# Dense stages of a graph network on one core: loops written out with constant waits, first-layer weights as row tiles of 32 or 64 rows

## The chip, the core and the metric

The kernel runs on one core of one Trainium2 chip. The metric is the device time of one execution in microseconds (us). A core has a matrix engine (PE, whose weight loads are listed as PEld), a vector engine (DVE), a scalar engine (ACT), a general engine (POOL) and a queue that issues transfers (SP). Each works through its own instructions in order, and they wait for each other on semaphores. PE writes only to PSUM, which the other engines read.

## The reference

12,500 nodes with 64 features and 212,500 edges pass through two residual layers. Cut to what matters here:

```python
def gcn(h, W, b):
    m = (h @ W)[src] * norm[:, None]
    return jax.ops.segment_sum(m, dst, num_segments=N) + b
h_nuc = elu(gcn(X[:, :32], W_nuc, b_nuc))          # 32 -> 128
h_surf = elu(gcn(X[:, 32:], W_surf, b_surf))       # 32 -> 128
x = layernorm(x + softmax(gcn(concat(h_nuc, h_surf), W_fuse, b_fuse)))
y = mlp3(x[source], WM1, WM2, WM3)                 # 64 -> 128 -> 128 -> 64
z = jax.ops.segment_sum(y, destination, num_segments=N)
x = layernorm(x + mlp3(concat(x, z), WU1, WU2, WU3))   # 128 -> 128 -> 128 -> 64
```

## The kernel before

Three sums over the edges take most of the time. Between and behind them stand three dense stages, and these are what is changed: `gcn_dense` (behind the first sum), `mlp("_m")` (behind the second) and `mlp("_u")` with `last` set (at the very end). Everything in them is float32.

The nodes lie in 98 blocks of 128. A dense stage takes them in 14 units of 7 blocks (UNITS, UB), 896 columns (UN). `stagger` sets the order of the work: an engine has a list of bodies, each with a lag k, and in step s it runs each body for unit s - k, in the list's order. The first steps and the last ones are written out; the steps between them, two to an iteration, are a hardware loop (`Fori`). In the loop a wait's value depends on the unit, so it is worked out in a register, and so are the addresses of the unit. `wait_apart` is a form of wait for that. In `gcn_dense` the loop covers steps 6 to 13, in `mlp("_m")` too, in `mlp("_u")` steps 8 to 13.

In `gcn_dense` POOL scales a unit (`scale`). On PE the list is `fuse` with lag 4, `turn` with lag 0, `hide` with lag 1. `turn` (L1576) transposes pairs of blocks, 64 features each, so that rows 0 to 63 of `agg_t` hold the features of the even blocks (h = 0, 512 columns) and rows 64 to 127 those of the odd ones (h = 1, 384 columns). `hide` (L1586) multiplies with the first-layer weights: for m = 0 (nuc, 32 features) and m = 1 (surf, the other 32), and for both h, a matmul over all 128 rows; the weights `w_gcn[:, h, m]` are zero but for the 32 rows that belong to (h, m). So of four matmuls each uses a quarter of its rows. `fuse` (L1595) multiplies with the second-layer weights: 7 blocks by 2 halves, 64 columns each. ACT copies the transposed unit (`copy`, L1607), applies the exponential (`exp`, L1620) and adds the bias (`linear`, L1613, from `ps_h` to `lin`), in this order, with lags 1, 3, 2. DVE makes the ELU (`elu`, L1552, lag 3), takes the result out (`leave`, L1558 and L1563, lag 4) and takes the negative part (`negative`, L1546, lag 2). `ps_h` has one buffer: `hide` of a unit waits, half by half, until `linear` of the unit before has read it (`lin_made`). `negative` writes the buffer that `fuse` two units earlier reads, so it waits for that (`fused`).

In `mlp` PE's list is `third` (L1709, lag 4), `turn` (L1692, lag 0), `second` (L1642, lag 2), `first` (lag 1). In `mlp("_m")` `first` is `stacked_layer` (L1648): two matmuls over 128 rows, with weights `wm1[:, h]` that are zero but for 64 rows. In `mlp("_u")` the first layer has 128 real rows. There DVE has the most bodies: `relu` (L1760), `normed` (L1792, L1793), `leave` (L1769 to L1779) and `variance` (L1785, L1786), the reason being the layer norm at the end; SP stores each finished unit.

Of the kernel before, what the change touches and what calls it, by code (L numbers as in the profile page):

```python
# [35 lines left out]
P = 128  # L36
NODES = 12500
EDGES = 212500
F = 64
H = 128  # L40
# [41 lines left out]
UB = 7  # L82
# [94 lines left out]
def build(nc, a, out):  # L177
    with ExitStack() as ctx:
# [1331 lines left out]
        def gcn_dense():  # L1510

            with nc.psum_tensor("ps_t", [P, 2, EVEN * P], F32) as ps_t, \
# [7 lines left out]
                scaled, turned, copied, hidden = sem("d_scaled"), sem("d_turned"), sem("d_copied"), sem("d_hidden")  # L1520
# [3 lines left out]
                with nc.Block() as block:  # L1524
                    @block.gpsimd
                    def _(pool):
                        def scale(u, c):
                            wait_past(pool, turned, u - 1)
                            nc.gpsimd.tensor_tensor(agg[c][:, 0:UB, :], Hf[:, bass.ds(UB * u, UB), :],  # L1529
                                                    over(dinv[:, bass.ds(UB * u, UB)]),  # L1530
                                                    ALU.mult).then_inc(scaled, 1)

                        stagger(pool, [(0, scale)], UNITS)

                    @block.vector
                    def _(dve):
# [31 lines left out]
                        stagger(dve, [(3, elu), (4, leave), (2, negative)], UNITS)  # L1568

                    @block.tensor  # L1570
                    def _(pe):
                        def turn(u, c):

                            wait_apart(pe, (scaled, u + 1), *([(copied, u - 1)] if not isinstance(u, int) or u > 1 else []))
                            for k in range(EVEN):
                                mm = nc.tensor.transpose(  # L1576
                                    ps_t[:, c, P * k:P * k + P],
                                    agg[c][:, 2 * k:2 * k + 2, :].rearrange("p j f -> p (j f)"), ident[:, :])
                            mm.then_inc(turned, 1)

                        def hide(u, c):
                            pe.wait_ge(copied, u + 1)
                            for m in range(2):
                                wait_past(pe, lin_made, 2 * u - 1 + m)
                                for h, n in enumerate((EVEN, UB - EVEN)):
                                    mm = nc.tensor.matmul(ps_h[:, m, h, 0:n * P], w_gcn[:, h, m * H:(m + 1) * H],  # L1586
                                                          agg_t[c][:, 0:n * P], start=True, stop=True)
                                mm.then_inc(hidden, 1)
# [11 lines left out]
                        stagger(pe, [(4, fuse), (0, turn), (1, hide)], UNITS)  # L1600

                    @block.scalar
                    def _(act):
                        def copy(u, c):
                            act.wait_ge(turned, u + 1)
                            wait_past(act, hidden, 2 * u - 2)
# [15 lines left out]
                        stagger(act, [(1, copy), (3, exp), (2, linear)], UNITS)  # L1622

        def mlp(tag, width, w1, w2, w3, hb, b3, last):


            with nc.psum_tensor("ps_t" + tag, [P, 2, 512], F32) as ps_t, \
# [3 lines left out]
                slots, cols = (UB, UN) if last else (2 * EVEN, EVEN * P)  # L1631
                bufs = [share((P, slots, width), (P, cols), (P, UN), (P, UN), (P, UB, F), (P, 4, UB),
# [37 lines left out]
                with nc.Block() as block:  # L1670
                    @block.gpsimd
                    def _(pool):
# [8 lines left out]
                        stagger(pool, [(0, take if last else keep)], UNITS)  # L1681

                    @block.tensor
                    def _(pe):
                        def turn(u, c):

                            wait_apart(pe, (taken, u + 1), *([(taken_x, u + 1)] if last else []),
                                       *([(copied, u)] if not isinstance(u, int) or u else []))
# [6 lines left out]
                        def first(u, c):  # L1695
                            pe.wait_ge(copied, u + 1)
                            wait_past(pe, one_act, u)
                            (layer if last else stacked_layer)(ps_1, w1, into_t[c]).then_inc(one, 1)
# [16 lines left out]
                        stagger(pe, [(4, third), (0, turn), (2, second), (1, first)], UNITS)  # L1715

                    @block.scalar
                    def _(act):
                        def copy(u, c):
                            act.wait_ge(turned, u + 1)  # L1720
                            wait_past(act, one, u - 1)
                            nc.scalar.activation(into_t[c], whole(ps_t, cols), ACT.Copy).then_inc(copied, 1)  # L1722

                        def relu(u, c):
                            act.wait_ge(one, u + 1)
# [19 lines left out]
                        stagger(act, [(0, take_x), (1, copy), (2, relu), (6, root), (5, square)] if last else  # L1745
# [3 lines left out]
                    def _(dve):  # L1749
# [46 lines left out]
                        if last:  # L1796
                            stagger(dve, [(3, relu), (6, normed), (4, leave), (5, variance)], UNITS)
                        else:
# [8 lines left out]
                            stagger(dve, [(0, norm), (3, relu), (4, leave)], UNITS)  # L1807

                    if last:
# [3 lines left out]
                        def _(sp):  # L1813
                            def store(u, blocks):
                                wait_apart(sp, (finished, u + 1))
# [3 lines left out]
                            store(0, UB)  # L1819
                            with sp.Fori(1, UNITS - 1) as u:  # L1820
# [78 lines left out]
```

## Time and profile before

| | us |
|---|---|
| median of 3 runs | 2167.35 (2162.83 to 2170.91) |
| the profiled execution | 2169.61 |
| its span | 2167.7 |
| of it `gcn_dense` | 872.9 to 977.9 |
| of it `mlp("_m")` | 1499.8 to 1577.8 |
| of it `mlp("_u")` | 2068.7 to 2165.8 |

The profiled execution is 2.3 us above the median; 1.9 us of its time lie outside the span. The times of rows are counted from the span's start. A timeline row gives the start, the time taken, the engine, the line, what is written and read, how many instructions are merged into it, and in brackets how long the engine had been idle and who ended that. The ends of matmuls are modelled: when the next matmul starts tells better how long the engine's slot was than the row's own duration does. A float32 product appears as two MATMUL instructions and two weight loads.

### The profile page before, as it was taken

How to read it: one execution, taken by the hardware profiler on the slowest of the kernel's cores; microseconds unless marked ns; L12 is line 12 of the kernel's file. 1: busy time of each engine (PE TensorE's matmuls, PEld its weight loads, DVE VectorE, ACT ScalarE, POOL GpSimd, SP SyncE). 2: the span in 40 equal slices, each digit the busy share in tenths (PEclk: the TensorE clock that was granted, in tenths of full speed). 3: DMA queues.
4: the chain of work that ended last, by engine and by line, in shares of the span. 5: the costliest groups of instructions: out<-in, count | busy, mean ns of one | idle time of the engine just before them, and what ended most of it. 6: DMA issues, size and time to landing. Idle time of an engine off the chain costs nothing. (4 is left out here: it accounts for less than half of the span.)

```text
span 2167.7 us, 42804 instructions
## 1 busy us (share of the span) xinstructions
PE 1917.6 (88%) x17527; PEld 1685.9 (78%) x17527; DVE 1201.5 (55%) x2258; ACT 923.8 (43%) x1916; POOL 1204.5 (56%) x1007
## 2 busy tenths in 40 slices
PE   0149999999999999997999999995979999999997
PEld 0138888888888888686898989893668999999964
DVE  6789999999999996562334343435520010101058
ACT  6559999999999997551000000001310000000043
POOL 3257887788778661201766666661007666666610
PEclk9999999999999999988999999997999999999998
DMA  4334545444545544008677777750086777777502
GB/s 124 89 131 188 197 192 195 193 192 193 199 192 195 196 192 183 1 0 360 248 297 283 292 283 293 296 215 3 0 344 236 305 300 294 306 297 289 198 14 46
DMA packets 70772, 436.26 MB, mean 201 GB/s; under 512 B 32195, under 2 KB 36280, under 8 KB 55480
## 3 DMA queue, kind: packets, MB, share of 16 engines
q1 hardware_dynamic: 35992, 387.08, 45.4%
q0 software_dynamic: 31568, 36.89, 6.5%
q10 hardware_dynamic: 3024, 9.64, 1.1%
q8 instruction: 136, 2.23, 0.4%
q14 instruction: 52, 0.43, 0.1%
HBM read 292.25 MB, written 141.28 MB: 200 GB/s over the span
## 5 line engine op out<-in xcount | busy, mean ns | idle before, releaser
L903 POOL DMA_INDIRECT rows<-table_dram,row_idx x924 | 1136.3, 1230 | 601.8 <-issue 236.0
L1304 PE MATMUL ps_sum<-region,HL 128*128 128x256 fp8e4 x7840 | 903.2, 274 | 5.0 <-DVE HL L789 5.0
L1304 PEld LDWEIGHTS ps_sum<-region,HL 128*128 128x128 f16 x7840 | 766.4, 99 | 94.9 <-DVE HL L789 5.2
L1156 ACT ACTIVATE region<-ps_cnt 128x392 uint16<-128x392 f32 x1280 | 615.6, 515 | 67.3 <-PE ps_cnt L1194 55.4
L1173 PE MATMUL ps_out<-region,HL 128*128 128x256 fp8e4 x3920 | 641.5, 273 | 1.4 <-ACT sums_t L1110 1.4
L1194 PE MATMUL ps_cnt<-hot_k,hot_l 128*128 128x196 bf16 x2560 | 574.1, 250 | 51.8 <-DVE hot_k L1056 51.1
L1173 PEld LDWEIGHTS ps_out<-region,HL 128*128 128x128 f16 x3920 | 364.3, 98 | 30.3 <-issue 1.9
L1331 ACT ACTIVATE sums_t<-ps_sum 128x256 f32<-128x256 f32 x80 | 30.7, 383 | 790.9 <-PE ps_sum L1304 746.6
L911 DVE TENSOR_TENSOR hot_g<-rel,iota_k 128x512 f16<-128x512 f16 x231 | 97.2, 423 | 448.2 <-PE ps_g L941 447.0
L1194 PEld LDWEIGHTS ps_cnt<-hot_k,hot_l 128*128 128x128 bf16 x2560 | 252.9, 99 | 81.7 <-ACT region L1156 50.7
L1056 DVE TENSOR_TENSOR hot_k<-hot_b,weight 128x1600 bf16<-128x1600 bf16 x320 | 301.5, 982 | 0.0
L1044 DVE TENSOR_TENSOR hot_b<-block,iota_k 128x800 bf16<-128x800 f16 x320 | 181.6, 568 | 58.9 <-ACT weight L1135 58.9
L1067 DVE TENSOR_TENSOR hot_l<-soft,iota_k 128x2048 bf16<-128x2048 f16 x160 | 194.6, 1216 | 0.0
L941 PE MATMUL ps_g<-hot_g,rows 128*128 128x128 f16 (+7 forms) x1116 | 95.0, 212 | 10.8 <-DVE hot_g L911 10.8
L949 PE MATMUL ps_node<-merge,sums_t 128*128 128x64 f32 x588 | 84.6, 270 | 8.5 <-ACT sums_t L1331 7.4
L817 DVE COPY Hf<-ps_node 128x128 f32<-128x128 f32 x49 | 14.3, 292 | 136.3 <-PE ps_node L949 136.3
L941 PEld LDWEIGHTS ps_g<-hot_g,rows 128*128 128x128 f16 x1116 | 76.3, 98 | 16.6 <-issue 12.2
L949 PEld LDWEIGHTS ps_node<-merge,sums_t 128*128 128x128 f32 x588 | 78.3, 196 | 11.0 <-ACT sums_t L1331 8.0
L840 DVE TENSOR_TENSOR soft<-Hf,ps_node 128x128 f32<-128x128 f32 x49 | 14.1, 287 | 128.2 <-PE ps_node L949 127.8
L830 ACT ACTIVATE soft<-soft 128x128 f32<-128x128 f32 x49 | 15.2, 309 | 133.8 <-DVE soft L846 133.8
L1529 POOL TENSOR_TENSOR region<-Hf,dinv 128x448 f32 (+1 forms) x14 | 13.7, 983 | 99.5 <-PE ps_t L1576 52.8
L1595 PEld LDWEIGHTS ps_f<-w_fuse,region 128*128 128x128 f32 x392 | 51.5, 212 | 5.1 <-issue 1.9
(191 smaller groups left out, 1288.8 us busy)
## 6 DMA issues: line engine op xcount, KB each, us to landing
region<-counts_dram SPq DMA_DIRECT2D x78, 3136.0 KB, 10.7
counts_dram<-region SPq DMA_DIRECT2D x40, 3136.0 KB, 10.7
rows<-table_dram,row_idx POOLq DMA_INDIRECT x924
table_dram<-HL ACTq DMA_DIRECT2D x21, 448.0 KB, 15.2
out_dram<-X SPq DMA_DIRECT2D x13, 224.0 KB
region<-row_first_in SPq DMA_DIRECT2D x1, 832.0 KB, 4.4
region<-edge_rows_in,row_of POOLq DMA_INDIRECT x25, 3.7
region<-edge_rows_in SPq DMA_DIRECT2D x1, 309.0 KB
```

Source lines behind the costliest of these rows:

```text
L903: nc.gpsimd.indirect_dma_start(out=rows[:, TB * k + i, :], out_offset=None, in_=self.table, in_offset=bass.IndirectOffsetOnAxis(ap=row_idx ...
L911: nc.vector.tensor_tensor(hot_g[:, n % self.HOTS, :, :].rearrange("p t (s q) -> p t s q", q=WIDE), rel_4[:, TB * n:TB * n + TB, :].unsquee ...
L941: mm = nc.tensor.matmul(self.bank(b)[:, lo - BANK * b:up - BANK * b], rows[:, TB * k + i, :], hot_g[:, n % self.HOTS, i, lo - at:up - at], ...
L949: mm = nc.tensor.matmul(to[:, F * c:F * c + F], sums_t[:, P * c:P * c + P], merge[:, :], start=True, stop=True)
L1044: nc.vector.tensor_tensor(hot_b[:, at, :, :].rearrange("p w (s q) -> p w s q", q=WIDE), block_4[:, b, PART * part:PART * part + PART, :].u ...
L1056: nc.vector.tensor_tensor(hot_k[:, part_slot(j, part), :, :, :].rearrange("p w d (s q) -> p w d s q", q=WIDE), hot_b[:, part % (BATCH // P ...
L1067: nc.vector.tensor_tensor(hot_l[:, n % 2, :, :].rearrange("p w (s q) -> p w s q", q=WIDE), lo_4[:, b, own, :].unsqueeze(2).broadcast_to((P ...
L1156: nc.scalar.activation(duo_out(buffer(j), d), duo_in(d), ACT.Copy).then_inc(evicted, 1)
L1173: mm = nc.tensor.matmul(ps_out[:, 0:DP], HL[:, h, :], counts8[buffer(j)][:, h, :], start=h == 0, stop=h == NB - 1, skip_group_check=True)
L1194: mm = nc.tensor.matmul(ps_cnt[:, d % RING, k % DUO, 0:KEYS], hot_l[:, k // BATCH % 2, k % BATCH, :], hot_k[:, part_slot(j, k // PART), k ...
L1304: mm = nc.tensor.matmul(ps_sum[:, t % 2, 0:DP], HL[:, h, :], counts8[t % 3][:, h, :], start=h == 0, stop=h == NB - 1)
L1595: mm = nc.tensor.matmul(ps_f[:, F * k:F * k + F], neg[c][:, m, place(k):place(k) + P], w_fuse[:, m, :], start=m == 0, stop=m == 1)
```

## The change

`stagger` loses the loop: all steps are written out, every wait has a constant and every address is fixed. `wait_apart` goes from these stages. SP's stores are written out as well.

In `hide` the four matmuls no longer run over 128 rows: each takes only the 32 rows `own` of the weights and of `agg_t` that are not zero, so the four stand on rows 0 to 31, 64 to 95, 32 to 63 and 96 to 127, each with its own PSUM bank as before. In `stacked_layer` the two matmuls take rows 0 to 63 and 64 to 127. Each of these matmuls now raises a semaphore itself (`hidden[m]` twice a unit, `one` twice a unit), and the waits on them count so. The wait of `hide` for `linear` of the unit before stands once ahead of its first matmul, for both halves, where before each half waited for its own.

```diff
-def stagger(eng, stages, count):
+def stagger(stages, count):
     depth = max(k for k, _ in stages)
-    early = (depth + 3) // 2 * 2
-    def step(s, odd, low, high):
+    for s in range(count + depth):
         for k, body in stages:
-            if low <= k <= high:
-                body(s - k, (odd - k) % 2)
-    for s in range(early):
-        step(s, s % 2, 0, s)
-    with eng.Fori(early // 2, count // 2) as i:
-        for odd in range(2):
-            step(2 * i + odd, odd, 0, depth)
-    for s in range(count, count + depth):
-        step(s, s % 2, s - count + 1, depth)
+            if 0 <= s - k < count:
+                body(s - k, (s - k) % 2)
...
                         def hide(u, c):
                             pe.wait_ge(copied, u + 1)
+                            wait_past(pe, lin_made, 2 * u)
                             for m in range(2):
-                                wait_past(pe, lin_made, 2 * u - 1 + m)
                                 for h, n in enumerate((EVEN, UB - EVEN)):
-                                    mm = nc.tensor.matmul(ps_h[:, m, h, 0:n * P], w_gcn[:, h, m * H:(m + 1) * H],
-                                                          agg_t[c][:, 0:n * P], start=True, stop=True)
-                                mm.then_inc(hidden, 1)
+                                    own = slice(F * h + F // 2 * m, F * h + F // 2 * m + F // 2)
+                                    nc.tensor.matmul(ps_h[:, m, h, 0:n * P], w_gcn[own, h, m * H:(m + 1) * H],
+                                                     agg_t[c][own, 0:n * P], start=True, stop=True) \
+                                        .then_inc(hidden[m], 1)
...
                             for m in range(2):
-                                act.wait_ge(hidden, 2 * u + m + 1)
+                                act.wait_ge(hidden[m], 2 * u + 2)
...
-                def stacked_layer(ps, w, src):
+                def stacked_layer(ps, w, src, done):
                     for h, n in enumerate((EVEN, UB - EVEN)):
-                        mm = nc.tensor.matmul(ps[:, h, 0:n * P], w[:, h, :], src[:, 0:n * P], start=True, stop=True)
-                    return mm
+                        own = slice(F * h, F * h + F)
+                        nc.tensor.matmul(ps[:, h, 0:n * P], w[own, h, :], src[own, 0:n * P], start=True,
+                                         stop=True).then_inc(done, 1)
```

On PE in `gcn_dense`, the second half of a loop iteration stood so (ISA, REGISTER_ALU and COMPARE_AND_BRANCH are the loop's own instructions; sizes are those of what is written):

```order
L1595 MATMUL ps_f<-w_fuse,region 128x64 x13
L128 REGISTER_ALU
L1576 MATMUL ps_t<-ident,region 128x128 [waits d_copied,d_scaled]
L1576 MATMUL ps_t<-ident,region 128x128 x3
L137 ISA [waits d_copied]
L1586 MATMUL ps_h<-region,w_gcn 128x512 [waits lin_made]
L1586 MATMUL ps_h<-region,w_gcn 128x384
L1586 MATMUL ps_h<-region,w_gcn 128x512 [waits lin_made]
L1586 MATMUL ps_h<-region,w_gcn 128x384
L117 REGISTER_ALU
L117 COMPARE_AND_BRANCH
L1595 MATMUL ps_f<-w_fuse,region 128x64 [waits fused_out,elu_made]
```

and a step of the changed kernel stands so:

```order
L1588 MATMUL ps_f<-w_fuse,region 128x64 x13
L1567 MATMUL ps_t<-ident,region 128x128 [waits d_copied,d_scaled]
L1567 MATMUL ps_t<-ident,region 128x128 x3
L1579 MATMUL ps_h<-region,w_gcn 128x512 [waits lin_made,d_copied]
L1579 MATMUL ps_h<-region,w_gcn 128x384
L1579 MATMUL ps_h<-region,w_gcn 128x512
L1579 MATMUL ps_h<-region,w_gcn 128x384
L1588 MATMUL ps_f<-w_fuse,region 128x64 [waits fused_out,elu_made]
```

The matmuls keep their order; the wait on `lin_made` ahead of the third has moved ahead of the first, and the register work is gone.

On DVE in `mlp("_u")`, a step in the loop before (from `relu` on, `_u` marks the stage):

```order
L137 REGISTER_ALU [waits m_two_u]
L1760 TENSOR_SCALAR region<-ps_u,b_hid 128x896 [waits m_three_u]
L1791 REGISTER_ALU
L1792 RECIPROCAL region<-region 128x7 [waits l_std_made]
L1793 ISA [waits l_step_r]
L1793 TENSOR_TENSOR X<-X,region 128x448
L1765 REGISTER_ALU
L1769 TENSOR_TENSOR region<-ps_u,b_u 128x448 [waits l_finished,m_three_u]
L1777 ISA [waits m_biased_u]
L1777 TENSOR_TENSOR region<-region,X 128x448
L100 ISA
L1778 TENSOR_REDUCE region<-region 128x7 [waits l_step]
```

and the same step of the changed kernel:

```order
L1761 TENSOR_SCALAR region<-ps_u,b_hid 128x896 [waits m_three_u,m_two_u]
L1793 RECIPROCAL region<-region 128x7 [waits l_std_made]
L1794 TENSOR_TENSOR X<-X,region 128x448 [waits l_step_r]
L1770 TENSOR_TENSOR region<-ps_u,b_u 128x448 [waits l_finished,m_three_u]
L1778 TENSOR_TENSOR region<-region,X 128x448 [waits m_biased_u]
L1779 TENSOR_REDUCE region<-region 128x7 [waits l_step]
```

Nothing of the work on data has moved; the six register instructions between are gone.

## Rows read from the trace of the kernel before

**Rows 1.** The three stages: length, busy us of PE, PEld, DVE, ACT, POOL, granted clock

```profile
872.90:977.90 105.00, 100.00 (x560) 77.10 (x560) 63.57 (x84) 59.82 (x71) 12.68 (x13) 0.91 0.00 0
1499.80:1577.80 78.00, 72.90 (x364) 50.11 (x364) 40.96 (x56) 22.24 (x28) 8.14 (x14) 0.96 0.00 1
2068.70:2165.80 97.10, 81.05 (x406) 56.90 (x406) 71.47 (x126) 41.59 (x69) 7.75 (x13) 0.90 0.14 31
```

**Rows 2.** PE's timeline in `gcn_dense`, one unit in the middle and the next turn

```profile
917.16 0.61 PE L1576 MATMUL ps_t<-ident,region 128*128 128x128 f32 x4
917.60 3.17 PE L1586 MATMUL ps_h<-region,w_gcn 128*128 128x512 f32 x8
920.61 3.23 PE L1595 MATMUL ps_f<-w_fuse,region 128*128 128x64 f32 x28
923.68 0.60 PE L1576 MATMUL ps_t<-ident,region 128*128 128x128 f32 x4
```

**Rows 3.** Group of fuse's matmuls in 890 to 955 us: count, busy us, mean ns

```profile
L1595 PE MATMUL ps_f<-w_fuse,region 128*128 128x64 f32 x280 | 32.5, 273 | 0.0
```

**Rows 4.** DVE's timeline in the same unit, leave and the negative part

```profile
917.58 0.62 DVE L1558 TENSOR_TENSOR Hf<-ps_f,dinv 128x448 f32 x1 [1.53 <-PE ps_f L1595]
...
918.88 1.15 DVE L1546 TENSOR_SCALAR region<-region 128x896 f32<-128x896 f32 x2
```

**Rows 5.** ACT's timeline in the same unit, and linear at the stage's start

```profile
883.78 1.89 ACT L1613 ACTIVATE region<-ps_h,b_gcn 128x896 f32<-128x896 f32 x2
...
919.53 1.79 ACT L1620 ACTIVATE region<-region 128x896 f32<-128x896 f32 x2 [1.04 <-DVE region L1546]
921.23 1.89 ACT L1613 ACTIVATE region<-ps_h,b_gcn 128x896 f32<-128x896 f32 x2
```

**Rows 6.** PE's timeline in `gcn_dense`, its start and its end

```profile
884.91 3.25 PE L1586 MATMUL ps_h<-region,w_gcn 128*128 128x512 f32 x8 [1.79 <-ACT region L1613]
888.00 3.23 PE L1595 MATMUL ps_f<-w_fuse,region 128*128 128x64 f32 x28
...
953.23 3.23 PE L1595 MATMUL ps_f<-w_fuse,region 128*128 128x64 f32 x28
...
963.40 6.20 PE L1595 MATMUL ps_f<-w_fuse,region 128*128 128x64 f32 x28 [0.81 <-DVE Hf L1558]
```

**Rows 7.** Stretches for PE alone: length, busy us (instructions), granted clock

```profile
874.60:878.00 3.40, 3.40 (x6) 0.50 0.00 0
878.00:882.50 4.50, 4.50 (x16) 1.00 0.00 0
...
970.40:976.60 6.20, 6.18 (x28) 0.50 0.00 0
```

**Rows 8.** PE's timeline in `mlp("_m")`, one unit in the middle

```profile
1521.84 1.67 PE L1642 MATMUL ps_m<-region,wm 128*128 128x512 f32 x4
1523.34 1.67 PE L1648 MATMUL ps_m<-region,wm 128*128 128x512 f32 x4
1524.85 1.67 PE L1709 MATMUL ps_m<-wm,region 128*128 128x64 f32 x14
1526.35 0.61 PE L1692 MATMUL ps_t_m<-ident,region 128*128 128x128 f32 x4
```

**Rows 9.** DVE's timeline in `mlp("_u")`, relu of three steps

```profile
2106.53 1.15 DVE L1760 TENSOR_SCALAR region<-ps_u,b_hid 128x896 f32<-128x896 f32 x1
...
2141.21 1.15 DVE L1760 TENSOR_SCALAR region<-ps_u,b_hid 128x896 f32<-128x896 f32 x1
2146.48 1.15 DVE L1760 TENSOR_SCALAR region<-ps_u,b_hid 128x896 f32<-128x896 f32 x1
```

**Rows 10.** PE's timeline in `mlp("_u")`, two turns and a wait late in the loop

```profile
2086.33 0.93 PE L1692 MATMUL ps_t_u<-ident,region 128*128 128x128 f32 x7
...
2091.62 0.94 PE L1692 MATMUL ps_t_u<-ident,region 128*128 128x128 f32 x7
...
2131.13 3.27 PE L1642 MATMUL ps_u<-region,wu 128*128 128x512 f32 x8 [0.54 <-DVE region L1760]
```

More of the change, by code:

```diff
@@ L1519, in gcn_dense @@
                 padded = sem("padded")
-                scaled, turned, copied, hidden = sem("d_scaled"), sem("d_turned"), sem("d_copied"), sem("d_hidden")
+                scaled, turned, copied = sem("d_scaled"), sem("d_turned"), sem("d_copied")
+                hidden = [sem(f"d_hidden{m}") for m in range(2)]
                 neg_made, exp_made, lin_made = sem("neg_made"), sem("exp_made"), sem("lin_made")
@@ L1566, in leave @@
                                 apply_absolute_value=True)
-                        stagger(dve, [(3, elu), (4, leave), (2, negative)], UNITS)
+                        stagger([(3, elu), (4, leave), (2, negative)], UNITS)
                     @block.tensor
@@ L1599, in _ @@
                         pe.wait_ge(padded, 2)
-                        stagger(pe, [(4, fuse), (0, turn), (1, hide)], UNITS)
+                        stagger([(4, fuse), (0, turn), (1, hide)], UNITS)
                     @block.scalar
@@ L1605, in copy @@
                             act.wait_ge(turned, u + 1)
-                            wait_past(act, hidden, 2 * u - 2)
+                            for m in range(2):
+                                wait_past(act, hidden[m], 2 * u - 2)
                             nc.scalar.activation(agg_t[c], ps_t[:, c, :], ACT.Copy).then_inc(copied, 1)
@@ L1631, in mlp @@
                 slots, cols = (UB, UN) if last else (2 * EVEN, EVEN * P)
+                ones_a_unit = 1 if last else 2
                 bufs = [share((P, slots, width), (P, cols), (P, UN), (P, UN), (P, UB, F), (P, 4, UB),
@@ L1679, in keep @@
                             nc.gpsimd.tensor_copy(unit(X, u), into[c][:, 0:UB, :]).then_inc(kept, 1)
-                        stagger(pool, [(0, take if last else keep)], UNITS)
+                        stagger([(0, take if last else keep)], UNITS)
                     @block.tensor
@@ L1685, in turn @@
                         def turn(u, c):
-                            wait_apart(pe, (taken, u + 1), *([(taken_x, u + 1)] if last else []),
-                                       *([(copied, u)] if not isinstance(u, int) or u else []))
+                            pe.wait_ge(taken, u + 1)
+                            if last:
+                                pe.wait_ge(taken_x, u + 1)
+                            wait_past(pe, copied, u)
                             for k in range(UB if last else EVEN):
@@ L1697, in first @@
                             wait_past(pe, one_act, u)
-                            (layer if last else stacked_layer)(ps_1, w1, into_t[c]).then_inc(one, 1)
+                            if last:
+                                layer(ps_1, w1, into_t[c]).then_inc(one, 1)
+                            else:
+                                stacked_layer(ps_1, w1, into_t[c], one)
                         def second(u, c):
@@ L1714, in _ @@
                             pe.wait_ge(padded, 2)
-                        stagger(pe, [(4, third), (0, turn), (2, second), (1, first)], UNITS)
+                        stagger([(4, third), (0, turn), (2, second), (1, first)], UNITS)
                     @block.scalar
@@ L1744, in _ @@
                             nc.scalar.activation(stat[:, 2, :], stat[:, 0, :], ACT.Sqrt).then_inc(std_made, 1)
-                        stagger(act, [(0, take_x), (1, copy), (2, relu), (6, root), (5, square)] if last else
+                        stagger([(0, take_x), (1, copy), (2, relu), (6, root), (5, square)] if last else
                                 [(1, copy), (2, relu)], UNITS)
@@ L1814, in store @@
                             def store(u, blocks):
-                                wait_apart(sp, (finished, u + 1))
+                                sp.wait_ge(finished, u + 1)
                                 sp.dma_start(full[:, bass.ds(UB * u, blocks), :],
                                              X[:, bass.ds(UB * u, blocks), :]).then_inc(stored, 16)
-                            store(0, UB)
-                            with sp.Fori(1, UNITS - 1) as u:
+                            for u in range(UNITS - 1):
                                 store(u, UB)
```

15 lines of the change are left out of this document (8 added, 7 removed).

## The prediction

> **What bounds the kernel now.** I read the stretches by stage first, then PE's timeline in one unit, then the other engines in the same unit. Outside the three dense stages no instruction changes, so the whole difference has to come from them. In `gcn_dense` PE is busy 100.0 of 105.0 us, DVE 63.6, ACT 59.8 [rows 1]. In the middle PE never waits: `turn` takes a slot of 0.44 us (917.16 to 917.60), `hide` 3.01, `fuse` 3.07, together 6.52 a unit [rows 2]. Loop steps and written-out steps have this same period: from `fuse` of unit 0 at 888.00 to that of unit 10 at 953.23 are ten periods of 6.52 [rows 6]. So here the register work of the loop is hidden behind PE, and only a shorter `hide` can gain. In `mlp("_m")` it is the same picture: `second`, `first` and `third` have slots of 1.50 each, `turn` 0.44 to 0.45, 4.95 a unit [rows 8]. In `mlp("_u")` PE is at 5.29 a unit early (2086.33 to 2091.62), but late in the loop it waits for DVE's `relu` [rows 10]. DVE's steps there last 34.68 us for six (2106.53 to 2141.21), 5.78 each, while the first written-out step behind the loop takes 5.27 [rows 9].
>
> **The row tiles in `hide`.** A float32 product is two instructions; their columns are 2 x (2 x 512 + 2 x 384) = 3584 in 3.01 us, 0.84 ns a column, so 0.43 us for an instruction with 512 and 0.32 for one with 384 [rows 2]. Call the four products A (512), B (384), C (512), D (384), on four different sets of 32 rows. The second instruction of a product uses the same rows as its first, so it has to follow; PE takes instructions in order, so what can overlap is the second of one product with the first of the next. A's first runs to 0.43; A's second beside B's first, which ends at 0.75; B's second beside C's first, to 1.18; C's second beside D's first, to 1.50 for D's; D's second to 1.82. So `hide` comes to 1.8 us, not to a quarter of 3.01. No row of this trace shows two matmuls side by side. The bounds are 3.01 (no overlap) and 0.86 (all four side by side, two instructions of 512 in a row); I take 1.81, which needs nothing but order and separate rows.
>
> A change between full height and row tiles, twice a unit, has no row either. It may cost nothing, or PE may have to run empty: a `fuse` matmul lasts 273 ns [rows 3] in a slot of 3.07 / 28 = 110 ns, so running empty costs up to 0.16 us each time. I take half, 0.16 a unit for both: `hide` 1.97 us. The Trainium skill has a rule against this change, in the page "TensorEngine Tiling (Array Packing)", section "Key Properties": changing the tiling mode drains the engine. If that drain is the whole 0.16 each time, the sum below has 28 x 0.08 = 2.2 us less gain, 2153.9; no row here shows it.
>
> **What is late next in `gcn_dense`.** PE alone would need 0.44 + 3.07 + 1.97 = 5.48 a unit. But there is a ring. `fuse` of a unit issues its last at 917.16 [rows 2]; `leave` follows at 917.58, `negative` at 918.88 [rows 4], `exp` at 919.53, `linear` from 921.23 to 923.12 [rows 5]: 5.96 us. From `linear` to `hide` add 0.14 (its first half, 0.99 of the 1.89 from 883.78, ends at 884.77 [rows 5]; `hide` starts at 884.91 [rows 6]). Then come `hide` and the `fuse` two units later. The ring thus gives two units in 5.96 + 0.14 + 1.97 + 3.07 = 11.14 us, 5.57 each. Before it did not bind: 9.17 + 3.01 = 12.2 at most, against 13.04 of PE. So the unit goes from 6.52 to 5.57, and the gain is cut a little by the ring. The moved wait is part of it: `hide` now waits for both halves of `linear`, and its four matmuls and the next `fuse` queue behind that.
>
> The sum: ten periods x 0.95 = 9.5 us; the last `hide` ahead of unit 11's `fuse` another 1.0. The two last `fuse` at half clock, 6.2 us each [rows 6, 7], hang on DVE's `leave` and stay. At the start `hide` of unit 2 waits for the whole `linear` of unit 1: 883.78 + 1.89 + 0.14 = 885.81 instead of 884.91, and `fuse` of unit 0 then starts at 885.81 + 1.97 = 887.78 instead of 888.00 [rows 5, 6], 0.2 gained. Against it: PE's pause there, 1.79 us before [rows 6], grows by about 1 us ahead of both second and third `hide`. At the very start the clock was at 1.2 GHz for 3.4 us, behind a pause, and came back in the dense `hide` [rows 7]. I count one more such fall: 3.4 us at half speed do 1.7 us less work. `gcn_dense`: -9.5 - 1.0 - 0.2 + 1.7 = **-9.0 us**.
>
> **`mlp("_m")`.** `first` becomes A (512), B (384): 0.43 for A's first, then A's second beside B's first (to 0.75), B's second to 1.07. Slot 1.50 [rows 8] to 1.07, plus 0.16 for the changes: 0.27 x 14 units = **-3.8 us**. Bounds: +4.6 (no overlap and 0.33 for changes) to -9.0 (0.86, free changes). Nothing else is late there: over the stage DVE is busy 41.0 us and ACT 22.2 against PE's 72.9 [rows 1], and PE's `second` stays full height.
>
> **`mlp("_u")`.** No matmul changes. The six loop steps lose their register work; DVE falls from 5.78 to its written-out 5.27, where PE's 5.29 takes over: 6 x 0.49 = **-2.9 us** [rows 9, 10]. Bounds 0 (if the longer steps came from elsewhere) and -3.1. SP's and POOL's register work is off the path: SP only stores what DVE has finished. Written-out code is longer to load; the written-out steps before show no such stall (5.27 against 5.78).
>
> **The sum.** -9.0 - 3.8 - 2.9 = -15.7. On the profiled execution's 2169.61 that is 2153.9; this execution lies 2.3 above the median 2167.35, so for the median I forecast 2151.7.
>
> **The rivals.**
>
> *No overlap.* The tiles run one after another, and only the costs remain. For it: in every row of this trace one matmul's slot follows the other's. Against it: they share no rows and no PSUM bank. Then `gcn_dense` stays PE-bound and loses 0.9 at the start (the later `hide`), the changes cost 28 x 0.16 = 4.5, `mlp("_u")` still gives 2.9: +2.5, 2169.9, with 2165 to 2175 for free or full changes.
>
> *All side by side.* `hide` 0.86 + 0.16 = 1.02: ring 9.17 + 1.02 = 10.19 for two units, 5.10 each: ten periods x 1.42, 1.4 at the end, 1.2 at the start, less 1.7 of clock, 15.1; `mlp("_m")` 14 x (1.50 - 1.02) = 6.7; with 2.9 that is -24.7, 2142.7. Against it stands the order of two instructions on the same rows. The Trainium skill, page "TensorE: Matmul & The Clock Gate", section "Measured speedup vs the span model", gives 3.07 times for four row tiles with 512 columns; by it 3.01 us would become an estimated 0.98, near this case. No run here shows it.
>
> *The clock stays low (slower).* Late in `gcn_dense` the clock fell although PE paused only 0.81 us [rows 6], and it stayed at 1.2 GHz through two whole `fuse`, 6.2 us each [rows 6, 7], with PE busy without a gap in each: `fuse`, whose matmuls stream 64 columns to a weight load, does not bring it back. What brought it back at 878 was the dense `hide` over full height [rows 7]. If a `hide` of quarter-height tiles, also shorter, no longer does, then once fallen the clock stays down: 2 x (3.07 + 0.44 + 1.97) = 10.96 a unit against 6.52, 4.44 x 11 = +48.8, less 6.7 of the two other stages: 2209.5. It decides from three units on: one at half clock costs 10.96 - 5.57 = 5.39, so three eat up the 15.7. For it: the start now has the longer pauses, so a fall is likely. Against it: the tiles follow each other without a gap and `turn` stands beside them. In `mlp("_m")` the full-height `second` guards against it.
>
> *Some falls.* The clock comes back, but one or two units more run at half: 2157 to 2163.
>
> **How the numbers follow.** My forecast (2145 to 2159, by free or full changes, with or without the clock's fall) 0.53; all side by side 0.08; no overlap 0.18; some falls 0.06; the clock stays low 0.15. About 0.5% is what a measurement of this kernel can tell from no change, here 10.8 us: under 2156.5 is faster, over 2178.2 slower. Faster: 0.53 less 0.03 at its upper end, plus 0.08, 0.58. Within: 0.03 + 0.18 + 0.06 = 0.27. Slower: 0.15. The range must leave out no more than 0.2; it runs from the best case's better end, 2140, to the upper end of no overlap, 2175, and leaves out the low clock.
>
> **What would show it.** In the profile after: PE's slot from `hide` to `fuse` near 1.8 to 2.0 us, with the starts of the next product's first instruction beside the former's second; `fuse` to `fuse` 5.5 to 5.6 us, and PE waiting for `linear` ahead of `hide`; `first` in `mlp("_m")` near 1.07 to 1.25; `relu` to `relu` at 5.3 throughout `mlp("_u")`. A slot of 3.0 shows no overlap; 0.9 to 1.0 all side by side; `fuse` slots of 6.2 in the middle of `gcn_dense` with a granted clock of 0.50 show the low clock. I am wrong above all if one of the last three appears.

## The result, and the profile after

The changed kernel takes 2151.19 us in the median of 19 runs, against 2166.43 for the kernel before in 19 runs beside it: a ratio of 0.9945, interval 0.9927 to 0.9963. The forecast was 2151.7. The number is right, but two terms behind it are not: the row tiles shorten `hide` by 1.94 us where the forecast allowed 1.04, and the clock takes that back, in some runs wholly. The 19 runs lie between 2144.22 and 2168.43, those of before between 2162.15 and 2170.91.

The profiled execution of the changed kernel is one of its longest, 2167.48 us, with a mean granted clock of 0.958. A later execution of the same code (called e10 below) took 2147.14. I read both, because the difference between them is the main finding. The first fence is the stages by windows in the changed kernel, cut with the same margins as [rows 1]: stretch, length, busy us of PE, PEld, DVE, ACT and POOL, then the granted clock.

```profile
873.70:983.50 109.80, 102.35 (x560) 80.86 (x560) 65.79 (x84) 59.50 (x71) 12.81 (x13) 0.64 0.00 1
1503.25:1579.05 75.80, 71.35 (x364) 43.20 (x364) 41.31 (x56) 22.35 (x28) 8.12 (x14) 0.93 0.00 1
2070.00:2163.80 93.80, 79.99 (x406) 56.83 (x406) 70.58 (x126) 41.04 (x69) 7.81 (x13) 0.90 0.14 33
```

The same three stages in e10:

```profile
873.60:965.20 91.60, 82.81 (x560) 65.48 (x560) 63.37 (x84) 59.26 (x71) 12.85 (x13) 0.80 0.00 1
1486.70:1561.10 74.40, 69.99 (x364) 43.06 (x364) 41.28 (x56) 22.34 (x28) 8.11 (x14) 0.94 0.00 1
2050.20:2143.50 93.30, 79.47 (x406) 56.71 (x406) 70.56 (x126) 40.98 (x69) 7.78 (x13) 0.90 0.14 33
```

Against 105.0, 78.0 and 97.1 [rows 1], `gcn_dense` is 4.8 us longer in the one execution and 13.4 shorter in the other. `mlp("_m")` gains 2.2 and 3.6, `mlp("_u")` 3.3 and 3.8. So of the 20.3 us between the two executions of one program 18.2 lie in `gcn_dense`. Its granted clock is 0.64 in the one, 0.80 in the other, and was 0.91 before.

**A unit at 2.4 GHz.** PE's timeline late in `gcn_dense` of the profiled execution (start, duration, and in brackets the wait ahead):

```profile
951.23 3.34 PE L1588 MATMUL ps_f<-w_fuse,region 128*128 128x64 f32 x28
954.41 0.61 PE L1567 MATMUL ps_t<-ident,region 128*128 128x128 f32 x4
955.00 1.13 PE L1579 MATMUL ps_h<-region,w_gcn 32*128 32x512 f32 x8
956.07 3.34 PE L1588 MATMUL ps_f<-w_fuse,region 128*128 128x64 f32 x28
...
960.19 1.13 PE L1579 MATMUL ps_h<-region,w_gcn 32*128 32x512 f32 x8 [0.34 <-ACT region L1607]
961.25 3.34 PE L1588 MATMUL ps_f<-w_fuse,region 128*128 128x64 f32 x28
```

The slot of `hide` (955.00 to 956.07) is 1.07 us where it was 3.01 [rows 2] and where the forecast had 1.97. From `fuse` to `fuse` two units later (951.23 to 961.25) it is 10.02, 5.01 a unit. Every second `hide` waits for `linear` (L1607), so the ring binds, as forecast. Its links are here: DVE's negative part, ACT's `exp` and `linear` ahead of the `hide` at 960.19.

```profile
955.80 1.15 DVE L1536 TENSOR_SCALAR region<-region 128x896 f32<-128x896 f32 x2
```

```profile
956.46 1.79 ACT L1614 ACTIVATE region<-region 128x896 f32<-128x896 f32 x2 [0.81 <-DVE region L1536]
958.16 1.89 ACT L1607 ACTIVATE region<-ps_h,b_gcn 128x896 f32<-128x896 f32 x2
```

`linear` ends at 958.16 + 1.89 = 960.05, and `hide` follows 0.14 later, the forecast's figure.

How the tiles lie beside each other is seen in four short stretches of that `hide`, for its matmuls alone. The count in brackets is how many instructions run in the stretch:

```profile
954.99:955.03 0.04, 0.03 (x4) 1.00 0.00 0
955.03:955.43 0.40, 0.40 (x4) 1.00 0.00 0
955.43:955.56 0.13, 0.13 (x8) 1.00 0.00 0
955.56:956.07 0.51, 0.51 (x8) 1.00 0.00 0
```

Four instructions start within 0.04 us, one of each product, and nothing starts for 0.4 us. Then four more start within 0.13 us, the second ones. (The ends of matmuls are modelled, so the first four still count in the later stretches.) The four products run side by side, each with its own second instruction behind its first: this is the rival "all side by side", which had 0.86 and the changes.

**A unit at 1.2 GHz.** The same timeline earlier in the same execution:

```profile
912.27 2.08 PE L1579 MATMUL ps_h<-region,w_gcn 32*128 32x512 f32 x8
914.28 6.24 PE L1588 MATMUL ps_f<-w_fuse,region 128*128 128x64 f32 x28
920.31 1.06 PE L1567 MATMUL ps_t<-ident,region 128*128 128x128 f32 x4
921.30 2.08 PE L1579 MATMUL ps_h<-region,w_gcn 32*128 32x512 f32 x8
```

The unit takes 9.03 us (912.27 to 921.30), with every slot at about twice its length and no wait in it. The low clock ends inside a tiled `hide`, the ninth of the stage:

```profile
939.37 1.83 PE L1579 MATMUL ps_h<-region,w_gcn 32*128 32x512 f32 x8
```

Its slot is 1.75 us (to the next `fuse` at 941.12), and that `fuse` runs at full speed. The granted clock by stretch, PE alone:

```profile
875.90:940.80 64.90, 61.57 (x272) 0.50 0.00 1
940.80:971.50 30.70, 28.64 (x240) 1.00 0.01 1
971.50:982.90 11.40, 9.96 (x47) 0.50 0.00 0
```

Before, PE's clock was at 0.50 for 3.4 us at the start and came back in the first `hide` of full height [rows 7]. Now it stays there for 65 us more, through six `fuse`.

**The other stages.** One unit of `mlp("_m")`:

```profile
1539.70 1.67 PE L1637 MATMUL ps_m<-region,wm 128*128 128x512 f32 x4
1541.30 1.12 PE L1644 MATMUL ps_m<-region,wm 64*128 64x512 f32 x4
1542.36 1.77 PE L1710 MATMUL ps_m<-wm,region 128*128 128x64 f32 x14
1543.97 0.61 PE L1690 MATMUL ps_t_m<-ident,region 128*128 128x128 f32 x4
1544.41 1.67 PE L1637 MATMUL ps_m<-region,wm 128*128 128x512 f32 x4
```

`first` (L1644) has a slot of 1.06, but `second` ahead of it grew from 1.50 to 1.60 and `third` behind it from 1.50 to 1.61 [rows 8]. Those two are the changes between full height and row tiles as the neighbours show them, 0.10 and 0.11. The unit went from 4.95 to 4.71 (1539.70 to 1544.41). The two products of `first` run side by side here too: both have started within the first 0.05 us (the matmuls of L1644 alone):

```profile
1541.28:1541.33 0.05, 0.03 (x2) 1.00 0.00 0
```

Two instructions of 512 columns in a row are 0.86, so 0.2 of the slot of 1.06 comes on top. In `mlp("_u")` PE's turns are 5.29 apart late in the stage too, and the wait for DVE's `relu` that stood there is gone [rows 10]:

```profile
2129.97 0.93 PE L1690 MATMUL ps_t_u<-ident,region 128*128 128x128 f32 x7
2130.74 3.17 PE L1637 MATMUL ps_u<-region,wu 128*128 128x512 f32 x8
...
2135.26 0.93 PE L1690 MATMUL ps_t_u<-ident,region 128*128 128x128 f32 x7
```

### The profile page after: what moved, and what is told of

It reads as the page before. It is cut to its first block and busy times, and to the rows that moved or that the text cites. A ratio compares the mean times of both kernels' runs of the same rounds, so it can differ in the third digit from the quotient of the medians.

```text
span 2165.7 us, 42301 instructions
## 1 busy us (share of the span) xinstructions
PE 1919.4 (89%) x17527; PEld 1684.5 (78%) x17527; DVE 1201.2 (55%) x2258; ACT 922.9 (43%) x1916; POOL 1247.1 (58%) x1007
## 5 line engine op out<-in xcount | busy, mean ns | idle before, releaser
L892 POOL DMA_INDIRECT rows<-table_dram,row_idx x924 | 1178.7, 1276 | 565.2 <-issue 241.8
L1588 PEld LDWEIGHTS ps_f<-w_fuse,region 128*128 128x128 f32 x392 | 66.4, 267 | 15.9 <-issue 14.9
L1588 PE MATMUL ps_f<-w_fuse,region 128*128 128x64 f32 x392 | 68.7, 356 | 1.6 <-DVE Hf L1548 1.6
```

The lines of the kernel that those rows point to most:

```text
L892: nc.gpsimd.indirect_dma_start(out=rows[:, TB * k + i, :], out_offset=None, in_=self.table, in_offset=bass.IndirectOffsetOnAxis(ap=row_idx ...
L1588: mm = nc.tensor.matmul(ps_f[:, F * k:F * k + F], neg[c][:, m, place(k):place(k) + P], w_fuse[:, m, :], start=m == 0, stop=m == 1)
```

## The experiments

Theory A: the row tiles overlap fully, and the low clock that they leave in the first units of `gcn_dense` makes the scatter of the runs. Theory B: the scatter comes from elsewhere, first taken to be the written-out code, later the tiled units themselves, at any place in the stage.

**e1_loops: the loops alone.** Everything of the change but the tiles: full height in both stages, and the wait for `linear` ahead of each half.

```diff
-                wait_past(pe, lin_made, 2 * u)
                 for m in range(2):
+                    wait_past(pe, lin_made, 2 * u - 1 + m)
...
-                        own = slice(F * h + F // 2 * m, F * h + F // 2 * m + F // 2)
+                        own = slice(0, P)
...
-                        own = slice(F * h, F * h + F)
+                        own = slice(0, P)
```

> Loops written out, first-layer matmuls full height with zero rows as before, hide waiting half by half as before. Theory A (the row tiles in gcn_dense leave the clock low for a varying number of units, and that alone makes the changed kernel's runs spread over 24 us): 2.9 to 3.3 us under the kernel before, all of it in mlp(_u), about 2163, and a spread no wider than the 9 us of the kernel before. Theory B (the written-out code brings the spread): runs spread over 15 us or more, and gcn_dense differs from run to run.

Measured: 2160.82 us (2157.81 to 2164.73, 12 runs), ratio 0.9982 (0.9972 to 0.9992). The runs lie within 7 us, so the written-out code does not bring the scatter. A unit of `gcn_dense` is still 6.53 us, as written-out loops alone should leave it:

```profile
913.54 3.23 PE L1588 MATMUL ps_f<-w_fuse,region 128*128 128x64 f32 x28
...
920.07 3.23 PE L1588 MATMUL ps_f<-w_fuse,region 128*128 128x64 f32 x28
```

In `mlp("_u")` DVE's `relu` follow each other at 5.29 from 2093.10 on, where six loop steps took 5.78 each [rows 9] (three steps ahead of that take 5.5 to 6.0); cut as in [rows 1] the stage went from 97.1 to 93.3 us. The ratio is worth 3.9 us (1.7 to 6.1 by its interval), the stage 3.8, the forecast 2.9. `gcn_dense` is 2.6 us shorter too in this trace (102.4), though its unit is not: 2.2 of that is its second-last `fuse`, 3.99 where it was 6.20, so the clock at the end of the stage moves without any tiles.

**e2_mlp_tiles: the tiles of `mlp("_m")` too.** The same kernel with `own = slice(F * h, F * h + F)` left as in the change.

> As e1_loops, and the first layer of mlp(_m) in two tiles of 64 rows; gcn_dense full height. Theory A: a unit of mlp(_m) at 4.71 instead of 4.95 as in the changed kernel, 14 x 0.24 = 3.4 us less than e1_loops, about 2160, with the spread of the kernel before. Theory B: spread of 15 us or more already here. Prediction's step (1.07 us slot and 0.16 for both changes of height): 3.8 less than e1_loops.

Measured: 2157.56 us (2154.82 to 2160.63, 7 runs), ratio 0.9966 (0.9952 to 0.9979), 3.3 less than e1. The unit above gives (4.95 - 4.71) x 14 = 3.4. The runs lie within 6 us, so these tiles bring no scatter either.

**e3_rows64: two row sets instead of four.** The changed kernel; in `hide` both halves of the outputs use the same 64 rows, so products A and C share their rows, and B and D theirs.

```diff
-                        own = slice(F * h + F // 2 * m, F * h + F // 2 * m + F // 2)
+                        own = slice(F * h, F * h + F)
```

> The changed kernel, but hide takes 64 rows a matmul (half of them zero): two sets of rows instead of four, so two products have to follow two others. Theory A: slot of hide 4 x 0.43 + 0.2 = 1.9 us at full clock, 5.6 a unit; at half clock hide is 3.8 us dense, so the clock comes back after one or two units and the runs spread less than the changed kernel's 24 us, median near 2151. In-order theory of the prediction (the second instruction of a product holds up the next product): A, then C on the same rows, would give 8 slots less the overlaps of B and D, about 2.2 us, 5.9 a unit, median near 2156. Theory B: same spread as the changed kernel.

Measured: 2150.2 us (2144.63 to 2153.83, 6 runs), ratio 0.9935 (0.9917 to 0.9953). PE's timeline of one `hide`:

```profile
900.33 1.98 PE L1579 MATMUL ps_h<-region,w_gcn 64*128 64x512 f32 x8
902.24 0.43 PE L1588 MATMUL ps_f<-w_fuse,region 128*128 128x64 f32 x2
```

The slot is 1.91 us. Four instructions of 512 columns at 0.43 are 1.72, and 0.1 comes on top at either end: one row set works off its own two products, and the other, shorter one lies fully beside it. The starts in the trace say the same: the instructions with 512 columns follow each other by 0.43 (900.860, 901.290, 901.719), those with 384 by 0.32 (900.760, 901.083, 901.405), and neither waits for the other. The forecast's order from product to product would have given some 2.2. This kernel needs longer in each `hide` than the changed one, and is no slower in the median. In its profiled execution the clock came back just behind the first `hide`, fell again in a pause of 2.85 us and came back in the `fuse` behind the third:

```profile
874.20:881.00 6.80, 5.79 (x17) 0.50 0.00 1
...
887.80:891.30 3.50, 3.50 (x11) 0.51 0.00 0
```

From there to 962.9 it stayed up. So it does not take a `hide` of full height: here the return followed one over 64 rows, 3.7 us long at half clock.

**e4_late_tiles: full height in the first four units.**

```diff
-    own = slice(F * h + F // 2 * m, F * h + F // 2 * m + F // 2)
+    own = slice(F * h + F // 2 * m, F * h + F // 2 * m + F // 2) if u >= 4 else slice(0, P)
```

> The changed kernel, but hide of units 0 to 3 full height, tiles of 32 rows from unit 4 on. Theory A: the dense full-height hide brings the clock back at the start as in the kernel before, then ten units run at 5.05: no run above 2160, median near 2148, spread under 12 us. Rival (units with tiles cannot hold the clock either): it falls again in the middle, runs up to 2168 as in the changed kernel.

Measured: 2144.5 us (2142.84 to 2149.24, 4 runs), ratio 0.9906 (0.9888 to 0.9924). It gives up the tiles in four of 14 units and is 6.7 us below the changed kernel. PE's timeline at the start of the stage, and the clock (PE alone):

```profile
873.28 4.01 PE L1579 MATMUL ps_h<-region,w_gcn 128*128 128x512 f32 x8
...
898.14 3.34 PE L1588 MATMUL ps_f<-w_fuse,region 128*128 128x64 f32 x28
...
908.31 3.34 PE L1588 MATMUL ps_f<-w_fuse,region 128*128 128x64 f32 x28
```

```profile
878.00:942.00 64.00, 60.03 (x448) 1.00 0.00 1
942.00:965.00 23.00, 20.39 (x92) 0.52 0.00 1
```

The first `hide` of full height has the clock back within itself, as before the change [rows 7]. The tiled units, from 897 on, hold it, at 10.17 for two (898.14 to 908.31), until 942. Then the last three `fuse` run at half speed, behind pauses of 0.8 us. (Four runs are few. But the 19 runs of the four kernels that have full height in the first four units, this one and e6, e7 and e8 below, all lie between 2139.99 and 2149.24.)

**e5_fill: all tiles kept, PE's pauses filled.** Products of full height and 256 columns, whose result nobody reads, stand in PE's pauses at both ends of the stage.

```diff
+    def fill(n):
+        for _ in range(n):
+            nc.tensor.matmul(ps_w[:, 0:2 * H], ident[:, :],
+                             w_gcn[:, :, :].rearrange("p a b -> p (a b)")[:, 0:2 * H],
+                             start=True, stop=True)
...
     def turn(u, c):
+        if u == 0:
+            fill(4)
...
     def hide(u, c):
+        if u in (1, 2):
+            fill(2 * u)
...
     def fuse(u, c):
+        if u > 11:
+            fill(1)
```

> The changed kernel with every row tile kept, and full-height products of 256 columns (their result is read by nobody) set into PE's pauses at the two ends of gcn_dense: four ahead of the first turn, two and four ahead of the second and third hide, one each ahead of the last two fuse. Theory A (only the way the stage begins decides how many units run at 1.2 GHz): the clock is at 2.4 GHz from the second hide at the latest, units of 4.8 and 5.3 us by turns from there, gcn_dense 90 to 96 us, median 2139 to 2147, and the runs lie within 9 us. Theory B (the tiled units themselves let the clock go, at any unit): units with fuse slots of 6.0 appear behind the start too, median 2148 to 2152 and runs spread over 15 us or more.

Measured: 2145.46 us (2136.14 to 2161.10, 6 runs), ratio 0.9913 (0.9883 to 0.9942). In the profiled execution (2140.32) the clock is as theory A has it, up from the first turn to the end, and the stage takes 82.7 us, less than the 90 to 96 expected:

```profile
875.70:955.10 79.40, 72.03 (x578) 1.00 0.00 1
```

But the scatter is there: 25 us where A expected 9 at most. The run at 2161.10 has a mean clock of 0.961, and no trace of it exists. So fillers at the start do not keep the clock in every run, or a fully tiled stage can lose it later; these runs do not tell which.

**e6_tail: e4, with the last `hide` at full height and one filler ahead of each of the last two `fuse`.**

```diff
-    own = slice(F * h + F // 2 * m, F * h + F // 2 * m + F // 2) if u >= 4 else slice(0, P)
+    own = slice(F * h + F // 2 * m, F * h + F // 2 * m + F // 2) if 4 <= u < UNITS - 1 else slice(0, P)
...
     def fuse(u, c):
+        if u > 11:
+            fill(1)
```

> The kernel with full-height hide in the first four units, now also in the last unit, and one full-height product of 256 columns (result unread) in PE's wait ahead of each of the last two fuse. If the fall of the clock at the end comes from PE's pauses around a short hide: the last three fuse take 3.2 instead of 6.2 us, 9 us less, the longer last hide costs 1.9: some 2138, at 2136 to 2141. If the pauses of 0.8 us alone bring it down whatever stands between: nothing is won, 2145 to 2147.

Measured: 2143.36 us (2141.54 to 2146.62, 5 runs), ratio 0.9898 (0.9883 to 0.9913). The end of the stage on PE:

```profile
950.27 3.31 PE L1591 MATMUL ps_f<-w_fuse,region 128*128 128x64 f32 x28 [0.32 <-DVE Hf L1549]
...
955.10 4.02 PE L1591 MATMUL ps_f<-w_fuse,region 128*128 128x64 f32 x28 [1.04 <-DVE Hf L1549]
```

The last two `fuse` take 3.31 and 4.02 instead of 6.20 each. This run changes two things, but e5 and e8 have the fillers with a tiled last `hide` and show 3.31 for both. The very last `fuse` takes 3.31 to 4.02 in these three traces and 4.65 to 6.21 in the nine without fillers: work in the pauses keeps the clock up there. By medians only 1.1 us of the expected 6 are left, and the median fits neither of the two outcomes that were named. Between the profiled executions it is 5.9, but that of e4 was its longest run, so e4's other runs have probably lost less at the end; they have no trace.

**e7_half_waits: e4 with the moved wait put back.**

```diff
-                wait_past(pe, lin_made, 2 * u)
                 for m in range(2):
+                    wait_past(pe, lin_made, 2 * u - 1 + m)
```

> The kernel with full-height hide in the first four units, with the wait of hide put back ahead of each half, so that the first two products start when the first half of linear is done. By the ring (the end of the second half of linear, then 0.14 and the last two products) nothing moves: the last two products still start with the end of linear and take 1.0; units of 4.8 and 5.3 us, time 2143.5 to 2146. If the moved wait itself costs, as the forecast's ring had it, units get shorter by 0.2 to 0.5: 2138 to 2142. If splitting them leaves two rounds of 1.0 in a row where PE is the bound: units longer by up to 0.5, 2147 to 2150.

Measured: 2143.3 us (2139.99 to 2143.64, 4 runs), ratio 0.9891 (0.9875 to 0.9907), 1.2 below e4, within its interval. PE's timeline in the ring:

```profile
901.08 1.58 PE L1579 MATMUL ps_h<-region,w_gcn 32*128 32x512 f32 x8
902.59 3.34 PE L1588 MATMUL ps_f<-w_fuse,region 128*128 128x64 f32 x28
...
912.60 3.34 PE L1588 MATMUL ps_f<-w_fuse,region 128*128 128x64 f32 x28
```

The first two products now start without a wait and every second slot grows to 1.51, but it ends with the last two products as before: 10.01 for two units (902.59 to 912.60), against 10.11 in e4 (903.47 to 913.58). So the moved wait costs 0.05 us a unit. At the start it costs 0.8: the third `hide` starts 11.53 us after the first turn (871.56 to 883.09), and 12.37 in e4.

**e8_best: e7 with fillers ahead of the third and the last `hide` and of the last two `fuse`, two each.**

```diff
     def hide(u, c):
+        if u in (2, UNITS - 1):
+            fill(2)
...
     def fuse(u, c):
+        if u > 11:
+            fill(2)
```

> Full-height hide in the first four units, row tiles behind them, the wait put back ahead of each half, and full-height products of 256 columns with an unread result in PE's pauses: two ahead of the third and of the last hide, two ahead of each of the last two fuse. Theory A (the start decides, and the pauses at the end): 1.2 GHz only in the first turn and hide; units of 4.8 and 5.2 us; the last fuse at 3.3 us; gcn_dense 85 to 88 us; median 2138 to 2141, within 6 us of each other. If the clock falls in the pauses at the end in spite of the fillers: 2142 to 2145. Theory B (tiles lose the clock at any unit): one or more runs above 2150.

Measured: 2141.43 us (2140.76 to 2144.42, 6 runs), ratio 0.9890 (0.9872 to 0.9909): 9.8 us below the changed kernel's median, just above theory A's 2138 to 2141, and within 4 us from run to run. `gcn_dense` took 84.1 us (cut 0.6 tighter than in the stage rows above, as for e9 and e10 below) and the clock was up for nearly all of it:

```profile
875.50:956.20 80.70, 79.16 (x568) 0.99 0.00 1
```

**e9_after and e10_after: the changed kernel twice more.** No edit; each gives a time with its own trace.

> The changed kernel as it is, one more execution with a profile, to set the time of a run beside the number of units that it ran at 1.2 GHz. Theory A: the low units are the first ones and follow each other; the run's time is that of the profiled one (2167.5) less what gcn_dense is shorter than 109.2 us, within 4 us. Theory B: low units lie between units at 2.4 GHz, or the time moves with another stage.

> The changed kernel as it is, one more execution with a profile. Theory A: the low units are the first ones and follow each other; the run's time is that of the profiled one (2167.5) less what gcn_dense is shorter than 109.2 us, within 4 us. Theory B: low units lie between units at 2.4 GHz, or the time moves with another stage.

Measured: 2167.68 us with a `gcn_dense` of 109.2, and 2147.14 with 91.0. By theory A the second should have been 2167.5 - (109.2 - 91.0) = 2149.3, within 4; it is 2.2 below. e9 repeats the first profile nearly to the tenth, low until 940.8. In e10 one `fuse` alone is at half clock at the start (PE's timeline, then the clock):

```profile
887.13 6.24 PE L1588 MATMUL ps_f<-w_fuse,region 128*128 128x64 f32 x28
...
894.15 2.06 PE L1579 MATMUL ps_h<-region,w_gcn 32*128 32x512 f32 x8
896.14 3.34 PE L1588 MATMUL ps_f<-w_fuse,region 128*128 128x64 f32 x28
...
906.25 3.34 PE L1588 MATMUL ps_f<-w_fuse,region 128*128 128x64 f32 x28
```

```profile
872.20:896.00 23.80, 19.01 (x80) 0.50 0.00 0
896.00:950.60 54.60, 51.39 (x426) 1.00 0.01 1
```

Five fewer `fuse` units at half clock, each 9.03 against 5.06 (896.14 to 906.25 for two), make 19.9. The second-last `fuse`, 6.21 here and 5.02 in the long execution, gives 1.2 back: 18.7, against the 18.2 measured. In all three traces the low units are the first ones and follow each other, but for the last two `fuse`, which are low again (the second-last of the long executions in part). Six of the changed kernel's 21 runs lie at 2166 to 2169; two of them are the traced ones with six low `fuse`. The other runs have no trace, but each of the 19 has a mean granted clock: 0.967 to 0.970 in the four below 2148, 0.961 and 0.962 at 2156 to 2158, 0.958 to 0.960 in the five above 2166.

## Why the prediction was right in the sum and wrong in its steps

**The slot of `hide` (wrong).** The step that failed is "PE takes instructions in order, so what can overlap is the second of one product with the first of the next": it gave 1.81 and, with the changes, 1.97. Measured are 1.07, and in e3 1.91 for two row sets. In these traces order holds within one set of rows; between sets nothing waits. By the forecast's own signs this is one of the cases that show it wrong (a slot of 0.9 to 1.0 for all side by side), and `fuse` slots of 6.0 in the middle of the stage (914.28 to 920.31) are another. The bound I kept for this, 0.86, plus 0.2 for the changes is what runs. I had called it improbable (0.08) for a reason that no row showed. The Trainium skill, in the page "TensorEngine Tiling (Array Packing)", section "Key Properties", says beside the drain that tiles operate independently. The trace agrees, and that sentence of the page I had not weighed. The factor of 3.07 that the Trainium skill gives in the page "TensorE: Matmul & The Clock Gate", section "Measured speedup vs the span model", stands against 3.01 / 1.07 = 2.8 here, with what the changes add inside the slot counted in and the 0.21 in the neighbours left out.

**The changes (too small).** 0.08 each were assumed, 0.16 a unit for both, and 0.16 each as the most. The neighbours alone lose 0.10 and 0.11: `second` 1.50 to 1.60 and `third` 1.50 to 1.61 in `mlp("_m")`, `turn` 0.44 to 0.54 (944.30 to 944.84) and `fuse` 3.07 to 3.18 (951.23 to 954.41) in `gcn_dense`. Another 0.2 lies inside the tiled slot, 1.06 and 1.07 against 0.86. Together that is 0.42 a unit. The added semaphore increments are not the cause: e1 has them at full height, and its `hide` keeps 3.01 (917.06 to 920.07) and its `fuse` 3.07. Whether PE really runs empty in that time, the traces do not say. The 2153.9 that the forecast gave for the dearest changes is also mis-summed: it counts 28 at 0.08 more, but there are two in each of 28 units, so by its own figures it is 2156.2.

**The ring (right).** The forecast's links from `negative` on hold to the hundredth, and with the true `hide` its formula gives 9.17 + 1.07 = 10.24 for two units; measured are 10.0 to 10.2. The rest is two links that moved against each other: from the end of the slot of `fuse` to `negative` 1.39 (954.41 to 955.80) instead of 1.72 [rows 2, 4], and the slot of `fuse` 3.18 instead of 3.07. That the unit stops at 5.0 and not at 0.54 + 3.18 + 1.07 = 4.79, PE's own work, is this ring. The moved wait is a small part of it, 0.05 a unit and 0.8 at the start (e7; forecast 0.9).

**The clock (wrong in size).** "I count one more such fall": 1.7 us. Measured in the three traces are one, six and six units at half clock, each 4.0 more. This is the rival "the clock stays low", but it ends by itself within the stage, after one unit or after six. The mechanism it named held in part: with four `hide` of full height the clock comes back in the first (e4), and a tiled `hide` does not bring it back reliably. But it is not unable to: in all three traces of the changed kernel the return lies in a tiled `hide` or at its end, the ninth (939.37) in two of them and the fourth (894.15 to 896.14) in e10. And in e3 it came back behind a `hide` of half height, nearly twice as long; which of height and length counts, no run here separates. The tiled units hold a clock that is up: 45 us in e4 (897 to 942), 54.6 in e10. Why the low stretch ends at 896 in one execution and at 941 in another is open: the units ahead of the return are alike in both, row by row.

**How they cancel.** With all four side by side the forecast's sum was 2142.7, including 1.7 for the clock; e8, which keeps the clock and gives up the tiles in four units, measured 2141.4, and the profiled execution of e5, with all tiles and the clock up, 2140.3. The changed kernel's median is 8.5 above that case, and its runs scatter as the number of low units does. That the two errors gave 0.5 us between forecast and median is chance.

**`mlp("_m")` (right by two errors) and `mlp("_u")` (right).** Forecast -3.8 and -2.9. Measured -3.4 by the unit and -3.3 by e2 against e1 for the first. That it came out so close is again chance: its 1.07 for `first` rests on the step that failed. Both products run side by side, 0.86, and the changes take 0.4 instead of 0.16; the two errors cancel to 0.04 a unit. For the second -3.3 and -3.8 in two traces, and -3.9 for e1's ratio as a whole (0.0018 x 2166). In `mlp("_m")` the stage gained only 2.2 in the execution in which its clock came back late. That register work of loops is hidden where PE is the bound, and counts where DVE is, holds in these stages: the unit of `gcn_dense` stayed 6.53 in e1.

## What to carry to other kernels

Price row tiles per set of rows: in these traces each set works off its own instructions, and the tiles cost the longest set plus about 0.4 us for going in and out of them, half of it in the neighbours' slots. Then read the granted clock in the units that follow a pause: long full-height matmuls there may be what lifts it, and it can pay to keep a few of them (e4 gave up four tiled units and won 6.7 us). One profile of such a kernel can show one of its longest executions or one of its shortest; look at the range of the runs before reading it.

## What the runs showed that I had not expected

Two instructions on different rows ran out of the order in which the products stand: in e3 the second instruction of B started at 900.760, ahead of that of A at 900.860. That each engine works through its own instructions in order, as the text ahead of the change has it, does not hold for PE here. The time at 1.2 GHz, once fallen, was not fixed by the program's instructions: 24 us in one execution and 68 in two others, over the same rows. Forecast and median agreed to 0.5 us all the same, while no mechanism of the forecast for `gcn_dense` but the ring had its size.
